# Layer 1's attention: a packed heads tile, and the sums over heads shared differently between GpSimd, PE and DVE

**Profiler page.** The page is one execution under the profiler, slowest core; times in us unless marked ns, Lnnn a source line. Parts: engine busy times, 40 slices in busy tenths (PEclk is TensorE's granted clock), DMA queues, the critical chain, the costliest instruction groups (busy, mean ns, idle before and its releaser), DMA issues.

```text
span 473.4 us, 8059 instructions
## 1 busy us (share of the span) xinstructions
PE 413.7 (87%) x2716; PEld 297.6 (63%) x2726; DVE 353.6 (75%) x608; ACT 241.6 (51%) x412; POOL 239.4 (51%) x215
## 2 busy tenths in 40 slices
PE   0799999999876999999866899975989999999995
PEld 0567776876564566666454688864766666666763
DVE  5586766673567788888667888866857898888884
ACT  3437666456244355455436534334566755666652
POOL 9233334233211566666300799983047656676661
PEclk9989999999867899999989899996799999999997
DMA  8200000000000011111002113002001111010001
GB/s 288 81 24 24 23 24 24 24 24 3 0 24 0 17 33 50 33 39 34 7 0 66 45 36 106 4 1 62 17 1 49 47 47 47 5 43 17 0 2 44
DMA packets 15328, 16.72 MB, mean 35 GB/s; under 512 B 2113, under 2 KB 12353, under 8 KB 15298
## 3 DMA queue, kind: packets, MB, share of 16 engines
q1 hardware_dynamic: 15298, 16.33, 11.7%
HBM read 11.86 MB, written 0.52 MB: 26 GB/s over the span
## 4 chain that ended last, share of the span: by engine, by line
PE 50%; DVE 16%; POOL 14%; issue 11%; ACT 5%; DMA 1%; POOLq 1%; DVEq 0%; another core or an unknown queue 0%; ACTq 0%
PE ps L1077 48%; POOL room L390 4%; POOL room L414 4%; DVE q_blk L1030 4%; POOL room L417 3%; POOL room L426 3%; DVE room L1024 2%; PE ps L1088 2%; DVE xn L703 1%; ACT room L453 1%; ACT rnd L453 1%; DMA resid<-x_dram 1%; ACT room L651 1%; DVE neg_max L784 1%; DVE stats L839 1%
## 5 line engine op out<-in xcount | busy, mean ns | idle before, releaser
L390 POOL TENSOR_TENSOR room<-room 128x512 f32<-128x512 f32 (+1 forms) x80 | 113.7, 1422 | 86.4 <-ACT room L584 49.0
L1077 PE MATMUL ps<-x_hi,exp_hi 128*128 128x512 f32 (+1 forms) x172 | 85.8, 499 | 4.2 <-DVE room L1024 3.0
L1077 PE MATMUL ps<-x_lo,exp_hi 128*128 128x512 f32 (+1 forms) x172 | 69.7, 405 | 0.0
L1077 PE MATMUL ps<-x_hi,exp_lo 128*128 128x512 f32 (+1 forms) x172 | 69.2, 402 | 0.0
L1030 DVE TENSOR_TENSOR q_blk<-room,q_blk 128x512 fp32r<-128x512 f32 (+1 forms) x54 | 66.4, 1230 | 3.2 <-ACT q_blk L453 3.1
L376 POOL TENSOR_TENSOR shift<-cst,neg_max 128x512 fp32r<-128x512 f32 x32 | 33.3, 1041 | 66.4 <-DVE neg_max L784 66.4
L453 ACT ACTIVATE room<-ps 128x512 f32<-128x512 f32 x56 | 33.2, 594 | 40.6 <-PE ps L1077 38.7
L1077 PE MATMUL ps<-q_blk 128*128 128x512 f32 (+1 forms) x162 | 48.5, 409 | 4.8 <-DVE q_blk L1030 4.4
L508 ACT ACTIVATE room<-ps 128x512 f32<-128x512 f32 x64 | 34.9, 596 | 34.2 <-PE ps L1077 34.0
L453 ACT ACTIVATE q_blk<-room 128x512 fp32r<-128x512 f32 (+1 forms) x54 | 34.0, 630 | 34.4 <-DVE room L1024 34.1
L1024 DVE TENSOR_TENSOR room<-room,ps 128x512 f32<-128x512 f32 (+1 forms) x54 | 36.5, 676 | 15.7 <-POOL room L390 14.6
(11 more groups left out here) (167 smaller groups left out, 804.9 us busy)
## 6 DMA issues: line engine op xcount, KB each, us to landing
exp_f<-experts_dram SPq DMA_DIRECT2D x9, 352.0 KB, 3.0
q_blk<-q_st SPq DMA_DIRECT2D x48, 64.0 KB, 2.0
exp_f<-experts_dram SPq DMA_DIRECT2D x16, 128.0 KB, 2.1
exp_d<-experts_dram SPq DMA_DIRECT2D x9, 192.0 KB, 2.9
room<-qk_w_dram SPq DMA_DIRECT2D x2, 512.0 KB, 6.4
exp_d<-experts_dram SPq DMA_DIRECT2D x16, 64.0 KB, 1.8
q_blk<-q_st SPq DMA_DIRECT2D x4, 192.0 KB, 3.4
resid<-x_dram SPq DMA_DIRECT2D x1, 512.0 KB, 4.2
```

Source lines behind the costliest of these rows:

```text
L390: pool.tensor_tensor(unit, unit, wbc[0:unit.shape[0], at, :], ALU.mult).then_inc(s["glw"], 1)
L1077: return pe.matmul(dst, lhs, rhs, start=start, stop=stop, skip_group_check=True)
```

**Timings so far.**

| what | value |
|---|---|
| time, median of 3 runs | 474.27 us (472.73 to 474.99) |
| span of the profiled execution | 473.4 us |
| attention loop of layer 1 | 267 to 321 us of the span |
| busy in 267 to 321 us | GpSimd 49.84 us, PE 47.39, DVE 43.59, ScalarE 20.26 |
| granted PE clock there | 0.97 of full speed |
| layer 0's maxima, scaled identity on GpSimd (L376) | 32 x 1041 ns, 66.4 us idle before them |

**Task.**

```python
def _L1_xattn_ref(Query, Key, Value, Wq, Wk, Wv, Wo):
    B, S, D = (2, 256, 128)
    H = 16
    DK = D // H
    b = Query.shape[0]
    q = (Query @ Wq.T).reshape(b, -1, H, DK).transpose(0, 2, 1, 3)
    k = (Key @ Wk.T).reshape(b, -1, H, DK).transpose(0, 2, 1, 3)
    v = (Value @ Wv.T).reshape(b, -1, H, DK).transpose(0, 2, 1, 3)
    scores = jnp.einsum('bhqd,bhkd->bhqk', q, k) / jnp.sqrt(jnp.float32(DK))
    attn = jax.nn.softmax(scores, axis=1)
    ctx = jnp.einsum('bhqk,bhkd->bhqd', attn, v)
    ctx = ctx.transpose(0, 2, 1, 3).reshape(b, -1, H * DK)
    return ctx @ Wo.T
...
x = x + _L0_xattn_ref(_layernorm(x), ctx_1024, ...)
x = x + _L0_ffn_ref(_layernorm(x), ...)
x = x + _L1_xattn_ref(_layernorm(x), ctx_1024, ctx_1024, L1_xattn_Wq, ...)
x = x + _L1_ffn_ref(_layernorm(x), ...)
```

**Modification.** GpSimd no longer makes the second sum. PE instead accumulates eight sums as two halves of 64 columns (four products of 128 columns), and a new DVE reduction adds the two before the reciprocal. GpSimd multiplies eight heads in place of four and DVE eight in place of twelve. The values of a head are written at its own 8 of the 32 columns of its slot, with zeros around them, so that four heads accumulate into the same 32 rows: a batch's heads fill 128 rows x 128 columns, copied in two alternating buffers, and one output product follows. The value tile is cleared again on GpSimd, in four parts, during layer 0's attention.

```diff
-POOL_HEADS = 4
+POOL_HEADS = 8
...
-        heads1 = sb("heads1", [P, G, P])
+        heads1 = sb("heads1", [P, 2, P])
...
+        own_cols = bass.AP(tensor=vals.tensor if isinstance(vals, bass.AP) else vals, offset=0,
+                           ap=[[2 * HB * H * SLOT, P], [GH * SLOT, 2 * HB * G], [SLOT + HD, GH], [1, HD]])
...
+        hsum1 = sb("hsum1", [P, UQ])
...
+                if n in (20, 22, 24, 26):
+                    pool.wait_ge(a0["pv"], G * HB)
+                    quarter = (n - 20) // 2
+                    pool.memset(vals[:, quarter // 2, quarter % 2 * 2:quarter % 2 * 2 + 2], 0.0).then_inc(ready["vals2"], 1)
...
-                pool.wait_ge(s["pairs"], u + 1)
-                pool.tensor_tensor(hsum[:, u % 2, 0:H // 4, :], hsum[:, u % 2, 0:H // 4, :],
-                                   hsum[:, u % 2, H // 4:H // 2, :], ALU.add).then_inc(s["fours"], 1)
...
             def weighted_values(b):
                 act.wait_ge(s["pv"], 2 * b + 2)
-                if b:
-                    act.wait_ge(s["wo"], b)
-                copy(heads1[:].rearrange("p g q -> p (g q)"), ps[:, 7, :]).then_inc(s["ot"], 1)
+                if b >= 2:
+                    act.wait_ge(s["wo"], b - 1)
+                copy(heads1[:, b % 2, :], ps[:, 7, (b % 2) * P:(b % 2 + 1) * P]).then_inc(s["ot"], 1)
...
-                copy(vals[:, half, :, :, 0:HD], ps[:, 4 + half, :].rearrange("p (b h d) -> p b h d", b=HB, h=H)
-                     ).then_inc(s["vcopy"], 1)
+                copy(own_cols[:, half * HB * G:(half + 1) * HB * G],
+                     ps[:, 4 + half, :].rearrange("p (n g d) -> p n g d", g=GH, d=HD)).then_inc(s["vcopy"], 1)
...
-                dve.reciprocal(hrec[:, u % 2, :], ps[:, 2 * (u % 3), 0:UQ]).then_inc(s["rec"], 1)
+                dve.tensor_reduce(hsum1[:], ps[:, 2 * (u % 3), 0:2 * UQ].rearrange("p (n q) -> p q n", n=2), AX_X,
+                                  ALU.add).then_inc(s["tot"], 1)
+                dve.wait_ge(s["tot"], u + 1)
+                dve.reciprocal(hrec[:, u % 2, :], hsum1[:]).then_inc(s["rec"], 1)
...
             def head_sum(u):
-                pe.wait_ge(s["fours"], u + 1)
+                pe.wait_ge(s["pairs"], u + 1)
                 for h in range(H // 4):
-                    ins = mm(ps[:, 2 * (u % 3), 0:UQ], ident, hsum[:, u % 2, h, :], h == 0, h == H // 4 - 1)
+                    ins = mm(ps[:, 2 * (u % 3), 0:2 * UQ].rearrange("p (n q) -> p n q", n=2), ident,
+                             hsum[:, u % 2, 2 * h:2 * h + 2, :], h == 0, h == H // 4 - 1)
...
-                for g in range(G):
-                    for j in range(GH):
-                        ins = mm(ps[SLOT * j:SLOT * (j + 1), 7, g * P + r * UQ:g * P + (r + 1) * UQ],
-                                 vals[:, b // HB, b % HB, GH * g + j, :], hprobs[:, u % 3, GH * g + j, :])
+                at = (b % 2) * P + r * UQ
+                for g in range(GH):
+                    for j in range(G):
+                        ins = mm(ps[SLOT * j:SLOT * (j + 1), 7, at:at + UQ], vals[:, b // HB, b % HB, GH * j + g, :],
+                                 hprobs[:, u % 3, GH * j + g, :], g == 0, g == GH - 1)
...
-                for g in range(G):
-                    ins = mm(ps[:, 6, 0:D], heads1[:, g, :], wo1[:, g, :], g == 0, g == G - 1)
-                ins.then_inc(s["wo"], 1)
+                mm(ps[:, 6, 0:D], heads1[:, b % 2, :], wo1).then_inc(s["wo"], 1)
```

More of the change, by code:

```diff
@@ L75 @@
 W_WO = _at + 2
-W_END = W_WO + G * D
+W_END = W_WO + D
 R_GATE, R_BP, R_RB = 0, H, H + HB * D
@@ L137, in two_layers @@
         hrec = sb("hrec", [P, 2, UQ])
-        heads1 = sb("heads1", [P, G, P])
-        first_v = heads1[0:1].rearrange("p g n -> p (g n)").rearrange("p (b h d) -> p b h d", b=HB, h=H)
+        heads1 = sb("heads1", [P, 2, P])
+        first_row = sb("first_row", [1, HT])
+        first_v = first_row[:].rearrange("p (b h d) -> p b h d", b=HB, h=H)
         logit = sb("logit", [P, B, E0])
@@ L183, in two_layers @@
         ln_g, ln_b = small[:, W_LN:W_LN + 1], small[:, W_LN + 1:W_LN + 2]
-        wo1 = small[:, W_WO:W_END].rearrange("p (g n) -> p g n", g=G)
+        wo1 = small[:, W_WO:W_END]
         def sems(prefix, names):
@@ L192, in two_layers @@
         LATE = 16 * 7
-        ready = sems("ready_", "own blocks keys vals0 vals1 rest rezeroed tanh split qk_hi negid")
+        ready = sems("ready_", "own blocks keys vals0 vals1 rest rezeroed vals2 tanh split qk_hi negid")
         a0 = sems("a0_", "var std norm xt ctxc xc clo lo v vcopy firstv first firstp firstb proj rnd stk "
@@ L197, in two_layers @@
         a1 = sems("a1_", "var std norm xt xc xlo v vcopy proj rnd stk blkv blks blk0 blk1 blk2 blk3 st max nm exp "
-                         "pairs fours sum rec wtd wtp pv ot wo res chain")
+                         "pairs sum tot rec wtd wtp pv ot wo res chain")
         ffn = [sems(f"f{k}_", "var std norm xt xc lo logit lmax e wp wt wtc wdma0 wdma1 ddma0 ddma1 whi wlo gu wb wbc "
@@ L407, in _, with pair_sums @@
             s = a1
-            def four_sums(u):
+            def pair_sums(u):
                 pool.wait_ge(s["exp"], u + 1)
@@ L415, in four_sums @@
                                    ALU.add).then_inc(s["pairs"], 1)
-                pool.wait_ge(s["pairs"], u + 1)
-                pool.tensor_tensor(hsum[:, u % 2, 0:H // 4, :], hsum[:, u % 2, 0:H // 4, :],
-                                   hsum[:, u % 2, H // 4:H // 2, :], ALU.add).then_inc(s["fours"], 1)
-            four_sums(0)
+            pair_sums(0)
             for u in range(UNITS):
                 if u + 1 < UNITS:
-                    four_sums(u + 1)
+                    pair_sums(u + 1)
                 pool.wait_ge(s["rec"], u + 1)
@@ L607, in weighted_values @@
                 act.wait_ge(s["pv"], 2 * b + 2)
-                if b:
-                    act.wait_ge(s["wo"], b)
-                copy(heads1[:].rearrange("p g q -> p (g q)"), ps[:, 7, :]).then_inc(s["ot"], 1)
+                if b >= 2:
+                    act.wait_ge(s["wo"], b - 1)
+                copy(heads1[:, b % 2, :], ps[:, 7, (b % 2) * P:(b % 2 + 1) * P]).then_inc(s["ot"], 1)
+            act.wait_ge(ready["vals2"], 4)
             for half in range(HALVES):
                 act.wait_ge(s["v"], half + 1)
-                copy(vals[:, half, :, :, 0:HD], ps[:, 4 + half, :].rearrange("p (b h d) -> p b h d", b=HB, h=H)
-                     ).then_inc(s["vcopy"], 1)
+                copy(own_cols[:, half * HB * G:(half + 1) * HB * G],
+                     ps[:, 4 + half, :].rearrange("p (n g d) -> p n g d", g=GH, d=HD)).then_inc(s["vcopy"], 1)
             act.wait_ge(s["var"], 1)
@@ L1523 @@
     small[:, W_LN], small[:, W_LN + 1] = a["L0_xattn_ln_g"], a["L0_xattn_ln_b"]
-    wo = np.zeros((GH, SLOT, G, D), f32)
-    wo[:, :HD] = a["L1_xattn_Wo"].T.reshape(G, GH, HD, D).transpose(1, 2, 0, 3)
-    small[:, W_WO:] = wo.reshape(P, G * D)
+    small[:, W_WO:] = a["L1_xattn_Wo"].T
     rows = np.concatenate([a["L0_xattn_gate"].reshape(-1)] + [a["L0_xattn_bp"]] * HB +
```

**After the run.** Run time went down by 1.4%.

The kernel takes 467.95 us (median of 4 runs, 466.59 to 469.17) against 474.63 us before in the same comparison (472.73 to 475.82): a ratio of 0.9859, 95% interval 0.9823 to 0.9894, or 6.7 us less. The profiled execution spans 464.8 us.

A forecast was written before the change was run, and what follows sets the result against it. GpSimd was taken to pace layer 1's attention loop, with DVE and PE close behind after the change. 1.5 us off the loop and 1.7 at the ends, together 3.2, gave 471.1 us, range 467.5 to 475.5.

The forecast's parts named there:

- GpSimd sets the pace before: Layer 1's attention loop: GpSimd's three operations take 3.42 us together, and one unit follows another every 3.4 us.
- GpSimd's work falls to 1.27 + 1.27 + 0.6 of stall, 3.2 with issue: Attention loop: second sum (1.20) goes, last multiply doubles to 512 columns, stall falls to 0.6; some 3.2 us a unit.
- The stall before: Attention loop: 0.88 us of GpSimd's two short operations, 2.15 together, put down to stalls behind DVE's multiply of 768 columns.
- A unit takes 3.3 us, 1.5 us off the loop: Layer 1's attention loop: 3.3 us a unit expected, 15 x 0.1 = 1.5 us less.
- three loops lay close together: Attention loop: GpSimd some 3.2 us a unit, DVE near 3.2, PE losing little; 3.3 a unit expected.
- DVE's side: Attention loop: DVE saves about 0.35 on the multiply, pays about 0.3 for the reduction, stays near 3.2 us a unit.
- The output product was priced at the end only: End of the attention: output product of 1.17 us becomes about 0.3; in the loop, PE was said to lose little.
- The end gives 1.7 us: Ends: second sum (1.2) leaves; reduction 0.35, longer multiply 0.4 added; copy 0.61 to 0.25, product 1.17 to 0.3; 1.7 less.
- Zeroing the value tile is free: Layer 0: zeroing the value tile falls in GpSimd's idle time there and should cost nothing.
- The rival, a longer GpSimd multiply that holds up PE and makes a unit 3.7 us: Attention loop: value products, maxima and scores wait, DVE starts each max later; 477.4 us; chance of slower 0.17.

**Why the change was faster, and where the prediction was right and wrong.**

The forecast was 471.1 us, 467.5 to 475.5; measured were 467.95. Direction and range held, but the gain was about twice the size forecast, 6.7 us in place of 3.2, and the term that was mis-sized is the loop.

The main cause: in the middle units of the attention loop (a unit is 64 queries) two limits lay side by side, and the change lifts both. GpSimd's second sum, which the change hands to PE, kept a unit at 3.3 to 3.4 us. The four output products, of which the change leaves one, kept it there too: in every second unit they stand in PE's queue ahead of what DVE needs next. With only the sums moved, a unit took 3.42 us in the mean of eight, with only the packed tile 3.34, before 3.41; with both, 3.09. With only the sums moved GpSimd had time over (busy 23.74 of 27.34 us, 26.68 of 27.31 before), and the units still came no faster. Making the one output product four times over in the changed kernel brought the unit back to 3.42 us and the time to 471.39.

These eight units give 2.6 of the 6.4 us that the traces show from the first reciprocal to the next layer. The sums moved alone gave 2.5 us there, all of it in the first four units, the last three and behind them.

- **GpSimd sets the pace before.** Right. Its three operations, two sums and a multiply, made up 3.42 us of means and a unit took 3.39. With the tile packed but the sums left as they were, GpSimd had 3.39 us of work and a unit took 3.34.
- **GpSimd's work falls to 1.27 + 1.27 + 0.6 of stall, 3.2 with issue.** Nearly right: 1.28 + 1.75, so the stall was 0.48 and the sum 3.03. The stall before, put at 0.88 of the 2.15 us that two operations of 256 columns took, was too high: one that no DVE multiply ran beside took 0.73, so about 0.69 was stall. That the stall comes from DVE's multiply was shown: with DVE multiplying one head in place of the change's eight, GpSimd's multiply took 1.32 us beside DVE's 0.23, and in the change 1.75 beside 0.76. The Trainium skill, "SBUF — State Buffer", section "Who interferes with whom", says that a DVE instruction with two SBUF inputs contends with a GpSimd instruction that reads SBUF. The trace agrees, by the same 1.75 and 1.32 us.
- **A unit takes 3.3 us, 1.5 us off the loop.** This step failed: a unit took 3.08 us in the chain, and the loop gave 4.4. On 3.2 for GpSimd the forecast added 0.1 because three loops lay close together; measured were GpSimd's own 3.03 and 0.05 of waits. DVE's side was put at 3.2 too and was lower: it was busy 23.43 us in the eight middle units of 24.69, 2.93 a unit, about as full as GpSimd with 23.79.
- **The output product was priced at the end only.** This is the step that misjudged the mechanism. Its saving, some 0.9 us, was counted once, at the last batch. In the loop it was worth far more: it stands ahead of the scores that DVE's next maximum needs and of DVE's addition to the residual, and with its old length and GpSimd relieved it costs DVE 0.61 us of idle time in every second unit. The wait could be seen in the trace before, where DVE stood idle 3.8 us for PE ahead of seven such additions, 0.54 each; GpSimd's pace hid nearly all of its cost. With GpSimd's relief alone the middle units gained nothing. That the loop gained what was forecast, and more, is therefore partly luck: the packed tile came with it.
- **The end gives 1.7 us.** The sum is right, 1.9, but partly by luck. The second sum left, and the copy fell by 0.32 us; the output product fell by 0.67 where 0.87 were forecast. Two things stood in no term. Before, PE's granted clock had fallen to 0.61 and 0.54 at 317 to 321 us, and the last value products took 1.08 us; after, it was 1.00 in this part of the attention and they took 0.65. Against that, the layer norm behind took 4.33 us, from its last statistics to the transposes, where it had taken 3.86; why is not shown.
- **Zeroing the value tile is free.** Right. The four operations took 0.95 us each in layer 0's attention, and layer 1's first exponential began no later (261.38 us against 262.30).
- **The rival, a longer GpSimd multiply that holds up PE and makes a unit 3.7 us.** Not seen: PE waited 2.9 us in 14 units for it ahead of the value products, and the unit fell to 3.08.

Handing four heads from DVE to GpSimd is not the cause: with twelve heads on DVE and four on GpSimd, as before, and all else as in the change, the kernel took 468.10 us. Not settled: the packed tile alone gained 1.4 us in the medians but only 0.6 in the trace from the first reciprocal to the next layer. In that trace PE's clock fell to 0.50 ahead of the last eight sums, which took 1.97 us in place of 1.11; what set the moment of the fall is not shown. And 2.3 us of the difference between the traces before and after lie outside the attention, within what single runs of a kernel differ by.

**What to carry to other kernels.**

Where one engine is full, look in each other engine's queue for what would be waited for if it were faster; here an output product of 1.05 us, nearly hidden before, cost a wait of 0.61 us every second unit once GpSimd was relieved. A part that gains little alone can be needed for a larger gain, so try the parts of a change singly and together. Price an instruction not only where it ends the chain but also by what stands behind it in its queue.

**What the runs showed of the hardware.**

The stall between DVE and GpSimd goes both ways. In the change's last units, a multiply of DVE that began at 308.29 us, while GpSimd was still at its sum (to 308.91), took 1.17 us in place of 0.69. And where four heads were left to GpSimd, its multiply of 256 columns, which in the loop began with 0.91 to 0.92 us of a DVE multiply still to run, took 1.50 us in place of 0.73. The Trainium skill, "SBUF — State Buffer", section "SBUF: two separate sides", has the one that starts first hold the shared pair for the whole instruction while the other fully blocks. The traces agree, up to a constant: the one that started second took longer by what the first had still to run, less some 0.14 us. That is 0.48 for 0.62 and 0.77 for 0.92 in these two cases, 0.51 for 0.65 in GpSimd's multiply at 284.40 us of the change (1.78 against 1.27), and 0.05 for 0.18 with DVE multiplying one head.

PE's sums over the heads cost the same with 128 columns as with 64: the eight passes of a unit took 1.05 us after and 1.00 to 1.10 before, with a mean of 276 ns for each in both kernels. Taking the second sum from GpSimd therefore cost PE nothing in the loop.
